# Mask biases straight from the raw mask words, and blocked rows told by the sum of the biases

## The chip, the cores and the metric

The kernel runs on one core of a Trainium2 chip. Times are microseconds on the device, of the slowest core, which here is the only one. Three runs of the kernel before were timed, and one more execution was recorded by the profiler.

## What is computed

Three attention blocks run one after the other over a batch of 8 sequences of 256 tokens with 256 features and 16 heads of 16 features.

```
# block 0: self attention over x;  block 1: x attends to ctx, then a feed-forward pair
x = x + mha(x, x, ...sW..., mask0)          # scores = where(mask, scores, -1e9); softmax; @ v; @ Wo + bo
x = x + mha(x, ctx, ...cW..., mask1)
x = x + relu(x @ W1 + b1) @ W2 + b2
# block 2: x attends to ctx, mask2 == 1 is blocked, then a layer norm
scores = where(mask2 == 1, -1e9, scores)
out = softmax(scores) @ v @ W_O.T + x
return layernorm(out) * gamma + beta
```

A row of scores whose keys are all blocked gives the same weight to every key, since all its scores are then the same constant. Such rows occur: mask0 blocks the valid tokens of a sequence. The masks of blocks 0 and 1 are bytes, in which 0 blocks; the mask of block 2 is 32-bit words, in which 1 blocks.

## The kernel before

**Tiling.** One unit of work is one sequence in one block: 24 units, 8 in each of the stages 0, 1 and 2. All activations lie with features on the 128 partitions, in two halves. The scores are made twice. `scores` (L461) makes them with queries on the partitions, so that VectorE can add `bias` and take each query's maximum (`row_max`, L704, one custom instruction per half of the queries). `scores_less_max` (L486) makes them with keys on the partitions, minus the maxima; it begins with a matmul that lays `bias_c` into PSUM (L496), and ScalarE then takes the exponential (`exp`, L890). So the mask is needed twice: `bias` with queries on the partitions, and `bias_a` (copied to `bias_c` by `hand_over`, L874) with keys on them.

**Pipeline.** The order of the work is written out by hand. A step handles five units at once, each in another phase: `a` (two units ahead: masks and projections of q, k, v), `b` (one ahead: scores and row maxima), `c` and `c_before` (exponentials and the product with v) and `d` (two behind: normalising, output projection, and for stage 1 the feed-forward pair, for stage 2 the layer norm). A step has 16 slots, k = 0 to 15, one for each head, and the table `AT` (L46) says in which slot an engine does what besides its heads. Each engine runs its own list in order, and semaphores join the lists: `reached(engine, semaphore, unit, per, count, back)` (L82) makes an engine wait until an earlier unit's event.

**The mask's way.** SyncE loads both layouts of a mask into `raw32` (`load_mask`, L307). VectorE makes `allow` from them (`set_allow`, L643, slot 12 of the step before). In slot 3 TensorE counts each query's allowed keys (`count_keys`, L416: two matmuls with a matrix of ones, L423, and four matmuls of two columns each, L426). VectorE makes `some` and `some_big` of the counts (`set_some`, L653, slot 3), `none` and `bias` (`set_bias`, L663, slot 4) and `bias_a` (`set_bias_a`, L674, slot 6). `take_q` (L685, slot 4) multiplies q by `some`, which makes q zero in rows with all keys blocked.

**What lies around it.** `count_keys` writes the PSUM bank `ps_d[1]`. The same bank takes the turned sums of unit `d` (`turn_sums`, L518, slot 0), which `normalise` (L721) reads in slots 0 and 1, one half of the queries in each. So the counting waits for both halves (`normed`, L421). `turn_ctx` (L528, slot 2) turns the normalised half rows and waits for them too. `turn_max` (L475, slot 2) turns the maxima of unit `c`. On TensorE the list of slot 2 is: `turn_max`, `scores` slot 2, `scores_less_max`, `turn_ctx`; the counting opens slot 3. `scores` for slot k waits until `row_max` of slot k-2 is done (L466). Queries and keys go through memory: `write_stacks` (L316) and `read_stacks` (L331) of SyncE write `q_img` and `k_img` and read them back as the stacks from which the next step's scores are made.

Of the kernel before, what the change touches and what calls it, by code (L numbers as in the profile page):

```python
# [49 lines left out]
    "act_max_hi": 1, "dve_max_lo": 2, "act_hand_over": 4, "dve_allow": 12, "pe_count": 3, "dve_masks": (3, 4, 6),  # L50
# [4 lines left out]
BIG = 1.0e30  # L55
# [93 lines left out]
def build(nc, t):  # L149
    ctx = ExitStack()  # L150
    with ctx:
# [35 lines left out]
        allow = sb("allow", [P, 2, HALVES, TOKENS], BF16)  # L187
        some = sb("some", [P, TOKENS], BF16)
        none = sb("none", [P, TOKENS], BF16)
        some_big = sb("some_big", [P, HALVES])  # L190
# [60 lines left out]
        allow_set, some_set, none_set, big_set = sem("allow_set"), sem("some_set"), sem("none_set"), sem("big_set")  # L251
# [9 lines left out]
        guess, seen_set = sem("guess"), sem("seen_set")  # L261
# [25 lines left out]
        def _(sp):  # L287
# [19 lines left out]
            def load_mask(a):  # L307

                reached(sp, allow_set, a, 2, 2, back=1)
# [103 lines left out]
        def _(pe):  # L413
            mm = nc.tensor.matmul

            def count_keys(a):  # L416

                reached(pe, allow_set, a, 2, 1)
                reached(pe, some_set, a, 1, 1, back=1)
                reached(pe, big_set, a, 1, 1, back=1)  # L420
                reached(pe, normed, a, 2, 2, back=4)  # L421
                for k in range(HALVES):
                    mm(ps_d[1][:, 0:TOKENS], ones[:], allow[:, 0, k, :], start=(k == 0), stop=(k == HALVES - 1))  # L423
                for q in range(HALVES):
                    for k in range(HALVES):
                        last = mm(ps_d[1][:, TOKENS + 2 * q:TOKENS + 2 * q + 2], allow[:, 0, k, q * P:(q + 1) * P],  # L426
                                  ones[:, 0:2], start=(k == 0), stop=(k == HALVES - 1))
                last.then_inc(count_mm, 1)
# [107 lines left out]
            def project_out(d):  # L536
                reached(pe, ctx_out, d, 1, 1)
                if d.u_min + 4 < UNITS:
                    reached(pe, some_set, d, 1, 5)
                    reached(pe, big_set, d, 1, 5)  # L540
# [45 lines left out]
            def step(a, b, c, c_before, d):  # L586
                for k in range(HEADS):
# [4 lines left out]
                    if a.valid and k == AT["pe_count"]:  # L592
                        count_keys(a)
# [38 lines left out]
        def _(dve):  # L632
# [10 lines left out]
            def set_allow(a):  # L643
# [3 lines left out]
                reached(dve, bias_set, a, 2, 2, back=1)  # L647
                raw, blocked = (raw32, 1.0) if a.stage == 2 else (raw8, 0.0)
                for o in range(2):
                    nc.vector.tensor_scalar(allow[:, o], raw[:, o], blocked, None,  # L650
                                            ALU.not_equal).then_inc(allow_set, 1)

            def set_some(a):  # L653
# [3 lines left out]
                reached(dve, bias_a_set, a, 1, 1, back=1)  # L657
# [449 lines left out]
```

## Time and profile before

| what | value |
|---|---|
| three timed runs, us | 833.5, 832.59, 826.08 (median 832.59) |
| the profiled execution, first to last instruction, us | 829.1 |
| granted TensorE clock, mean share of full speed | 0.959 |
| busy, us: TensorE matmuls, weight loads | 738.0, 602.2 |
| busy, us: VectorE, ScalarE, GpSimd | 508.0, 387.6, 150.9 |
| chain that ended last, share of the span: TensorE, DMA, SyncE's queue, VectorE | 67%, 15%, 5%, 4% |

The profile gives the profiled execution one time, its span of 829.1 us, which lies between the timed runs, 3.5 us under their median. In it a step of the pipeline is most often 26 to 29 us long, and 38.6 to 38.7 us where unit `d` is of stage 1 (so between 379 and 650 us). Engine names in the rows: PE is TensorE's matmuls, PEld its weight loads, DVE is VectorE, ACT ScalarE, POOL GpSimd, SPq SyncE's queue. A row of a timeline gives the start, the duration, the engine, the line in the kernel, the operation, out<-in, shape and how many; in brackets the idle time before it and what ended it.

### The profile page before, as it was taken

Reading aid. Unit: us, or ns where it says so; the run is one execution under the profiler, and the core shown is the slowest. Engines: PE = TensorE matmul, PEld = TensorE weight load, DVE = VectorE, ACT = ScalarE, POOL = GpSimd, SP = SyncE. Lnnn points to the kernel's source line nnn. Section 1 sums busy time; section 2 is a strip of 40 time slices with the busy share of each in tenths; the row PEclk is TensorE's granted clock in tenths of the full one; section 3 lists DMA queues with packets and bytes.
Section 4 is the critical chain, followed back from the end, with each engine's and each line's share of the span. In section 5 each row is a group of like instructions: output and inputs, shape, how many; then the busy total and the mean of one; then the engine's idle time right before and its main releaser. Section 6 shows DMA issues by size and latency. Waiting matters only on the chain.

```text
span 829.1 us, 18349 instructions
## 1 busy us (share of the span) xinstructions
PE 738.0 (89%) x5568; PEld 602.2 (73%) x5568; DVE 508.0 (61%) x2089; ACT 387.6 (47%) x764; POOL 150.9 (18%) x208
## 2 busy tenths in 40 slices
PE   2468949989799899999999999999999999999973
PEld 2356837877687677788888888888888877877752
DVE  5276827877667777737373645455464688777532
ACT  1424625565445555535353535444443555544630
POOL 3111501141211111202021111111010223230111
PEclk9969969999989999999999999999999999999995
DMA  3645654545665546625162535343352556554001
GB/s 101 168 139 156 171 164 145 164 131 174 198 190 167 182 132 181 162 83 158 68 177 65 174 88 161 84 150 109 122 141 90 167 159 185 174 150 130 30 26 38
DMA packets 103314, 113.10 MB, mean 136 GB/s; under 512 B 17296, under 2 KB 83856, under 8 KB 103152
## 3 DMA queue, kind: packets, MB, share of 16 engines
q1 hardware_dynamic: 99936, 106.73, 44.1%
q10 hardware_dynamic: 2464, 3.08, 1.2%
q0 software_dynamic: 848, 2.50, 0.8%
q8 instruction: 30, 0.49, 0.3%
q14 instruction: 36, 0.29, 0.1%
HBM read 67.45 MB, written 44.83 MB: 135 GB/s over the span
## 4 chain that ended last, share of the span: by engine, by line
PE 67%; DMA 15%; SPq 5%; DVE 4%; issue 4%; ACT 3%; POOL 2%; ACTq 0%; DVEq 0%; POOLq 0%
PE ps_a L436 12%; DMA k_img<-k_parts 10%; PE ps_s L470 9%; PE ps_t L498 7%; PE ps_t L496 7%; PE ps_o L513 7%; PE ps_d L581 7%; PE ps_d L570 7%; DMA q_stack<-q_img 4%; PE ps_d L545 3%; SPq L327 3%; SPq L346 2%; PE ps_d L552 2%; PE ps_d L532 1%; PE ps_d L524 1%
## 5 line engine op out<-in xcount | busy, mean ns | idle before, releaser
L713 DVE CUSTOM_DVE_ANT_0 ps_s<-ps_s,bias 128x256 f32<-128x256 f32 x768 | 305.8, 449 | 130.6 <-PE ps_s L470 130.3
L896 ACT ACTIVATE probs<-ps_t 128x512 f32<-128x512 f32 x384 | 226.0, 598 | 253.7 <-PE ps_t L498 248.8
L498 PE MATMUL ps_t<-q_stack,k_stack 100*128 100x256 f32 x768 | 229.7, 383 | 0.0
L470 PE MATMUL ps_s<-k_stack,q_stack 96*128 96x256 f32 x768 | 181.2, 321 | 51.4 <-DMA q_stack<-q_img 46.3
L470 PEld LDWEIGHTS ps_s<-k_stack,q_stack 96*128 96x128 f32 x768 | 125.8, 200 | 81.7 <-DMA q_stack<-q_img 29.7
L498 PEld LDWEIGHTS ps_t<-q_stack,k_stack 100*128 100x128 f32 x768 | 154.1, 201 | 10.4
L496 PE MATMUL ps_t<-bias_c,ident 128*128 128x512 bf16 x384 | 152.6, 397 | 1.1 <-ACT probs L896 1.0
L713 DVE DVE_READ_ACCUMULATOR2_ANT mx<- 128x1 f32 x768 | 107.4, 140 | 0.0
L513 PE MATMUL ps_o<-probs,v_c 128*32 128x256 f32 x1536 | 102.8, 385 | 0.0
L988 POOL TENSOR_TENSOR xq_parts<-xq,xq_parts 128x512 fp32r<-128x512 f32 x24 | 30.5, 1271 | 293.7 <-ACT xq_parts L856 248.1
L993 POOL TENSOR_TENSOR q_parts<-qf,q_parts 128x512 fp32r<-128x512 f32 x24 | 30.5, 1271 | 218.2 <-ACT q_parts L861 218.2
L513 PEld LDWEIGHTS ps_o<-probs,v_c 128*32 128x32 f32 x1536 | 40.1, 109 | 29.7
L581 PE MATMUL ps_d<-hid,w 128*128 128x256 f32 x256 | 58.7, 382 | 1.7 <-ACT hid L914 1.7
L570 PE MATMUL ps_d<-res,w 128*128 128x256 f32 x256 | 60.0, 382 | 0.0
L914 ACT ACTIVATE hid<-ps_d,b 128x256 f32<-128x256 f32 x64 | 26.8, 470 | 58.4 <-PE ps_d L570 58.4
L581 PEld LDWEIGHTS ps_d<-hid,w 128*128 128x128 f32 x256 | 47.4, 190 | 9.2 <-ACT hid L914 3.4
L496 PEld LDWEIGHTS ps_t<-bias_c,ident 128*128 128x128 bf16 x384 | 37.8, 98 | 21.3 <-ACT probs L896 4.1
L570 PEld LDWEIGHTS ps_d<-res,w 128*128 128x128 f32 x256 | 46.9, 190 | 8.8 <-issue 3.3
L436 PEld LDWEIGHTS ps_a<-xq_parts,wq 128*128 128x128 f32 x288 | 39.9, 210 | 14.2 <-issue 11.8
L436 PE MATMUL ps_a<-xq_parts,wq 128*128 128x256 f32 x288 | 44.7, 310 | 5.4 <-POOL xq_parts L988 5.4
L998 POOL TENSOR_TENSOR k_parts<-kf,k_parts 128x512 fp32r<-128x512 f32 x24 | 30.6, 1276 | 78.4 <-ACT k_parts L865 78.4
L750 DVE SCALAR_TENSOR_TENSOR res<-ps_d,b,res 128x256 f32<-128x256 f32 x16 | 7.7, 484 | 50.2 <-PE ps_d L581 50.2
(96 smaller groups left out, 832.7 us busy)
## 6 DMA issues: line engine op xcount, KB each, us to landing
q_img<-q_parts SPq DMA_DIRECT2D x72, 256.0 KB
k_img<-k_parts SPq DMA_DIRECT2D x72, 256.0 KB
k_stack<-k_img SPq DMA_DIRECT2D x96, 144.0 KB, 3.1
q_stack<-q_img SPq DMA_DIRECT2D x96, 144.0 KB, 3.3
k_stack<-k_img SPq DMA_DIRECT2D x48, 96.0 KB, 2.3
q_stack<-q_img SPq DMA_DIRECT2D x48, 96.0 KB, 2.3
x_wait<-res SPq DMA_DIRECT2D x16, 256.0 KB, 2.1
xq<-x_wait SPq DMA_DIRECT2D x16, 256.0 KB, 3.4
```

What stands on the lines that cost most here:

```text
L436: last = mm(ps_a[:, m * TOKENS:(m + 1) * TOKENS], stationary[:, left, k, m * P:(m + 1) * P], moving[:, right, k, :], start=(i == 0), stop= ...
L470: last = mm(ps_s[slot % 2][:, q * TOKENS:(q + 1) * TOKENS], q_stack[b.p][0:STACK_ROWS, slot // 2, q * P:(q + 1) * P], k_stack[b.p][0:STACK ...
L496: mm(ps_t[slot % 2][:], ident16[:], bias_c[c.p][:], start=True, stop=False, skip_group_check=True)
L498: last = mm(ps_t[slot % 2][:, k * TOKENS:(k + 1) * TOKENS], k_stack[c.p][0:MAX_ROWS, head_of(slot), k * P:(k + 1) * P], q_stack[c.p][0:MAX ...
L513: last = mm(ps_o[32 * j:32 * j + 32, (g % 2) * TOKENS:(g % 2 + 1) * TOKENS], v_c[c.p][:, k, 4 * g + j, :], probs[:, g % 2, j, k * TOKENS:( ...
L570: last = mm(ps_d[m2 % 2][:, m * TOKENS:(m + 1) * TOKENS], w1[:, k, o:o + P], res[d.p][:, k, :], start=(k == 0), stop=(k == HALVES - 1))
L581: last = mm(ps_d[m][:, 0:TOKENS], w2[:, k, m * P:(m + 1) * P], hid[:, k, :], start=(k == 0), stop=(k == HIDDEN // P - 1))
L713: nc.vector.tensor_tensor_reduce(at, at, bias[b.p][:, q], 1.0, -HUGE, ALU.add, ALU.max, mx[b.p][:, q, h:h + 1]).then_inc(max_set, 1)
L896: nc.scalar.activation(probs[:, slot // 4 % 2, slot % 4], ps_t[slot % 2][:], ACT.Exp, scale=SCALE).then_inc(exp_done, 1)
L988: nc.gpsimd.tensor_tensor(parts[:, 1], x[a.p][:], parts[:, 0].bitcast(F32), ALU.subtract).then_inc(x_lo, 2 if a.stage == 0 else 1)
L993: nc.gpsimd.tensor_tensor(q_parts[:, 1], qf[:], q_parts[:, 0].bitcast(F32), ALU.subtract).then_inc(q_lo, 1)
L998: nc.gpsimd.tensor_tensor(k_parts[:, 1], kf[:], k_parts[:, 0].bitcast(F32), ALU.subtract).then_inc(k_lo, 1)
```

## The change

Blocked entries are always -2^100 instead of -1e30 scaled by whether the row has any allowed key. Each bias is then one instruction from the raw words (compare, then multiply). `allow`, `none` and `some_big` go. The biases with keys on the partitions are first made in `keys`, one buffer (`set_keys`, slot 12 of the step before), and TensorE sums them over the keys: a sum of -256 x 2^100 tells a row with all keys blocked, which `some` marks with 0 (`set_some`). `take_q` now also waits for `some`. `bias_a` becomes a plain copy of `keys`. The four two-column matmuls go. The counting and `some` move from slot 3 to slot 2, `bias` from slot 4 to slot 1. On TensorE the counting now stands behind `turn_max` and ahead of `scores` of slot 2, with the same wait for both halves of `normed`. On VectorE `set_bias` stands behind the second `normalise` and ahead of `row_max` of slot 1; `set_some` stands behind `max_lo` and ahead of `row_max` of slot 2. The load of the next mask waits for `keys` and for `bias` of the unit before, instead of for `allow`.

```diff
@@ -47,12 +47,13 @@
     "pe_turn_sums": 0, "dve_normalise": (0, 1), "pe_turn_ctx": 2, "act_take_ctx": 3, "pe_project_out": 5,
     "dve_residual": 6, "dve_norm": 5, "pool_rstd": 13, "dve_norm_out": (13, 14, 15), "pe_hidden": (10, 10, 11, 12),
     "act_relu": (9, 9, 11, 11), "pe_ffn_out": (13, 13, 14, 14), "dve_ffn_residual": (13, 14), "pe_turn_max": 2,
-    "act_max_hi": 1, "dve_max_lo": 2, "act_hand_over": 4, "dve_allow": 12, "pe_count": 3, "dve_masks": (3, 4, 6),
+    "act_max_hi": 1, "dve_max_lo": 2, "act_hand_over": 4, "dve_keys": 12, "dve_bias": 1, "pe_count": 2, "dve_some": 2, "dve_bias_a": 6,
     "pe_q": 4, "dve_take_q": 4, "act_part_q": 5, "pool_lo_q": 8, "pe_k": 6, "act_take_k": 6, "act_part_k": 7,
     "pool_lo_k": 8, "pe_v": 10, "dve_take_v": 10, "act_x_hi": 0, "pool_x_lo": 0,
 }
 SCALE = HEAD ** -0.5
-BIG = 1.0e30
+BIG = 2.0 ** 100
+ALL_BLOCKED = -TOKENS * BIG
 HUGE = 3.0e38
 EPS = 1e-5
 NEWTON = 3
...
@@ -306,7 +305,9 @@
 
             def load_mask(a):
 
-                reached(sp, allow_set, a, 2, 2, back=1)
+                reached(sp, keys_set, a, 1, 1, back=1)
+                apart(sp, sp_passed)
+                reached(sp, bias_set, a, 1, 1, back=1)
                 apart(sp, sp_passed)
                 raw = raw32 if a.stage == 2 else raw_words
                 for o in range(2):
...
@@ -413,18 +414,13 @@
         def _(pe):
             mm = nc.tensor.matmul
 
-            def count_keys(a):
-
-                reached(pe, allow_set, a, 2, 1)
+            def count_blocked(a):
+
+                reached(pe, keys_set, a, 1, 1)
                 reached(pe, some_set, a, 1, 1, back=1)
-                reached(pe, big_set, a, 1, 1, back=1)
                 reached(pe, normed, a, 2, 2, back=4)
                 for k in range(HALVES):
-                    mm(ps_d[1][:, 0:TOKENS], ones[:], allow[:, 0, k, :], start=(k == 0), stop=(k == HALVES - 1))
-                for q in range(HALVES):
-                    for k in range(HALVES):
-                        last = mm(ps_d[1][:, TOKENS + 2 * q:TOKENS + 2 * q + 2], allow[:, 0, k, q * P:(q + 1) * P],
-                                  ones[:, 0:2], start=(k == 0), stop=(k == HALVES - 1))
+                    last = mm(ps_d[1][:, 0:TOKENS], ones[:], keys[:, k, :], start=(k == 0), stop=(k == HALVES - 1))
                 last.then_inc(count_mm, 1)
 
 
...
@@ -537,7 +533,6 @@
                 reached(pe, ctx_out, d, 1, 1)
                 if d.u_min + 4 < UNITS:
                     reached(pe, some_set, d, 1, 5)
-                    reached(pe, big_set, d, 1, 5)
                 w_out = wo[d.stage]
                 if d.stage < 2:
                     for m in range(HALVES):
...
@@ -640,50 +635,38 @@
             nc.vector.tensor_copy(ident16[:], ident[:]).then_inc(signs_set, 1)
             dve.wait_ge(const_set, 4)
 
-            def set_allow(a):
+            def blocked_bias(out, a, o):
+
+                raw, blocked = (raw32, 1.0) if a.stage == 2 else (raw8, 0.0)
+                return nc.vector.tensor_scalar(out, raw[:, o], blocked, -BIG, ALU.is_equal, ALU.mult)
+
+            def set_keys(a):
                 landed(dve, mask_ready, a, 32)
                 reached(dve, count_mm, a, 1, 1, back=1)
                 reached(dve, bias_a_set, a, 1, 1, back=1)
-                reached(dve, bias_set, a, 2, 2, back=1)
-                raw, blocked = (raw32, 1.0) if a.stage == 2 else (raw8, 0.0)
-                for o in range(2):
-                    nc.vector.tensor_scalar(allow[:, o], raw[:, o], blocked, None,
-                                            ALU.not_equal).then_inc(allow_set, 1)
+                blocked_bias(keys[:], a, 0).then_inc(keys_set, 1)
+
+            def set_bias(a):
+
+                reached(dve, max_set, a, 2 * HEADS, 2 * HEADS, back=2)
+                blocked_bias(bias[a.p][:], a, 1).then_inc(bias_set, 1)
 
             def set_some(a):
 
                 reached(dve, count_mm, a, 1, 1)
                 reached(dve, q_out, a, 2, 2, back=1)
-                reached(dve, bias_a_set, a, 1, 1, back=1)
-                nc.vector.tensor_scalar(some[:], ps_d[1][:, 0:TOKENS], 1.0, None, ALU.min).then_inc(some_set, 1)
-                nc.vector.tensor_scalar(
-                    some_big[:], ps_d[1][:, TOKENS:TOKENS + 4].rearrange("p (q two) -> p q two", two=2)[:, :, 0],
-                    1.0, BIG, ALU.min, ALU.mult).then_inc(big_set, 1)
-
-            def set_bias(a):
-
-                reached(dve, some_set, a, 1, 1)
-                nc.vector.tensor_scalar(none[:], some[:], -1.0, 1.0, ALU.mult, ALU.add).then_inc(none_set, 1)
-                reached(dve, big_set, a, 1, 1)
-                reached(dve, allow_set, a, 2, 2)
-                reached(dve, max_set, a, 2 * HEADS, 2 * HEADS, back=2)
-                for q in range(HALVES):
-                    nc.vector.tensor_scalar(bias[a.p][:, q], allow[:, 1, q], some_big[:, q:q + 1],
-                                            some_big[:, q:q + 1], ALU.mult, ALU.subtract).then_inc(bias_set, 1)
+                nc.vector.tensor_scalar(some[:], ps_d[1][:, 0:TOKENS], ALL_BLOCKED, None, ALU.not_equal
+                                        ).then_inc(some_set, 1)
 
             def set_bias_a(a):
 
-                reached(dve, none_set, a, 1, 1)
+                reached(dve, keys_set, a, 1, 1)
                 reached(dve, handed, a, 2, 2, back=2)
-
-                nc.vector.tensor_tensor(bias_a[a.p][:], allow[:, 0], none[:, None, :].broadcast_to([P, HALVES, TOKENS]),
-                                        ALU.max).then_inc(seen_set, 1)
-                reached(dve, seen_set, a, 1, 1)
-                nc.vector.tensor_scalar(bias_a[a.p][:], bias_a[a.p][:], BIG, -BIG, ALU.mult, ALU.add
-                                        ).then_inc(bias_a_set, 1)
+                nc.vector.tensor_copy(bias_a[a.p][:], keys[:]).then_inc(bias_a_set, 1)
 
             def take_q(a):
                 reached(dve, q_mm, a, 1, 1)
+                reached(dve, some_set, a, 1, 1)
                 reached(dve, q_lo, a, 1, 1, back=1)
                 for m in range(HALVES):
                     nc.vector.scalar_tensor_tensor(out=qf[:, m], in0=ps_a[:, m * TOKENS:(m + 1) * TOKENS],
...
@@ -704,7 +687,7 @@
             def row_max(b, slot):
                 reached(dve, s_mm, b, HEADS, slot + 1)
                 if slot == 0:
-                    reached(dve, bias_set, b, 2, 2)
+                    reached(dve, bias_set, b, 1, 1)
                     reached(dve, m_turned, b, 1, 1, back=2)
                 h = head_of(slot)
                 apart(dve, dve_passed)
...
@@ -803,13 +786,16 @@
                     for q in range(HALVES):
                         if d.valid and k == AT["dve_normalise"][q]:
                             normalise(d, q)
-                    if a_next.valid and k == AT["dve_allow"]:
-                        set_allow(a_next)
+                    if a_next.valid and k == AT["dve_keys"]:
+                        set_keys(a_next)
                     if c.valid and k == AT["dve_max_lo"]:
                         max_lo(c)
-                    for part, set_part in enumerate((set_some, set_bias, set_bias_a)):
-                        if a.valid and k == AT["dve_masks"][part]:
-                            set_part(a)
+                    if a.valid and k == AT["dve_bias"]:
+                        set_bias(a)
+                    if a.valid and k == AT["dve_some"]:
+                        set_some(a)
+                    if a.valid and k == AT["dve_bias_a"]:
+                        set_bias_a(a)
                     if a.valid and k == AT["dve_take_q"]:
                         take_q(a)
                     if a.valid and k == AT["dve_take_v"]:
```

## Rows read from the trace of the kernel before

**Rows 1.** The profile page's chain of waits, shares of the span by line:
```profile
PE ps_a L436 12%; DMA k_img<-k_parts 10%; PE ps_s L470 9%; PE ps_t L498 7%; PE ps_t L496 7%; PE ps_o L513 7%; PE ps_d L581 7%; PE ps_d L570 7%; DMA q_stack<-q_img 4%; PE ps_d L545 3%; SPq L327 3%; SPq L346 2%; PE ps_d L552 2%; PE ps_d L532 1%; PE ps_d L524 1%
```

**Rows 2.** Two stretches: us, busy us of PE, PEld, DVE, ACT, POOL; clock, DMA, GB/s:
```profile
379.00:650.00 271.00, 268.96 (x1908) 223.87 (x1907) 144.31 (x598) 124.40 (x261) 35.44 (x28) 1.00 0.41 121
286.00:289.50 3.50, 3.50 (x20) 3.01 (x17) 2.56 (x13) 1.85 (x4) 0.00 (x0) 0.51 1.05 275
```

**Rows 3.** Chain of waits from 327 to 338 us: start, us, what:
```profile
327.69 6.28 DMA k_img<-k_parts
...
337.88 0.35 PE ps_s L470
```

**Rows 4.** Timeline of TensorE's matmuls, step that begins at 376 us:
```profile
377.73 0.38 PE L483 MATMUL ps_a<-ident,mx 128*16 128x128 f32 x2
378.13 0.51 PE L470 MATMUL ps_s<-k_stack,q_stack 96*128 96x256 f32 x2
...
379.38 0.38 PE L423 MATMUL ps_d<-allow,ones 128*128 128x256 bf16 x2
379.60 0.24 PE L426 MATMUL ps_d<-ones,allow 128*128 128x2 bf16 x4
379.70 0.48 PE L470 MATMUL ps_s<-k_stack,q_stack 96*128 96x256 f32 x2
```

**Rows 5.** Timeline of TensorE's weight loads, the same step:
```profile
378.13 0.30 PEld L470 LDWEIGHTS ps_s<-k_stack,q_stack 96*128 96x128 f32 x2 [0.30 <-DVE mx L713]
378.47 0.10 PEld L496 LDWEIGHTS ps_t<-bias_c,ident 128*128 128x128 bf16 x1
...
379.49 0.26 PEld L426 LDWEIGHTS ps_d<-ones,allow 128*128 128x128 bf16 x4
379.68 0.30 PEld L470 LDWEIGHTS ps_s<-k_stack,q_stack 96*128 96x128 f32 x2
```

**Rows 6.** Timeline of VectorE, the same step:
```profile
377.93 0.14 DVE L713 DVE_READ_ACCUMULATOR2_ANT mx<- 128x1 f32 x1
...
378.29 0.42 DVE L731 TENSOR_TENSOR hid<-ps_d,rcp 128x256 f32<-128x256 f32 x1
...
379.35 0.14 DVE L713 DVE_READ_ACCUMULATOR2_ANT mx<- 128x1 f32 x1
```

**Rows 7.** Timeline of VectorE, the step that begins at 494 us:
```profile
493.89 0.14 DVE L713 DVE_READ_ACCUMULATOR2_ANT mx<- 128x1 f32 x1
...
494.18 0.42 DVE L731 TENSOR_TENSOR hid<-ps_d,rcp 128x256 f32<-128x256 f32 x1
```

**Rows 8.** The same instruction L731 on VectorE, step at 117 us:
```profile
117.96 0.42 DVE L731 TENSOR_TENSOR hid<-ps_d,rcp 128x256 f32<-128x256 f32 x1
```

**Rows 9.** Timeline of TensorE's matmuls, the steps at 117 and 170 us:
```profile
118.71 0.63 PE L483 MATMUL ps_a<-ident,mx 128*16 128x128 f32 x2
...
176.85 2.07 PE L436 MATMUL ps_a<-xq_parts,wq 128*128 128x256 f32 x8 [1.96 <-POOL xq_parts L988]
```

**Rows 10.** Timeline of VectorE, the step that begins at 338 us:
```profile
344.68 0.88 DVE L689 SCALAR_TENSOR_TENSOR qf<-ps_a,cols,some 128x256 f32<-128x256 f32 x2 [1.06 <-PE ps_a L436]
...
346.96 1.16 DVE L679 TENSOR_TENSOR bias_a<-allow,none 128x512 bf16<-128x512 bf16 x1
...
349.66 0.43 DVE L713 CUSTOM_DVE_ANT_0 ps_s<-ps_s,bias 128x256 f32<-128x256 f32 x1 [1.21 <-PE ps_s L470]
```

**Rows 11.** All of one line: engine, operation, count, ns min/median/max, first and last start:
```profile
L650 DVE TENSOR_SCALAR allow<-raw x48: 416/420/426, 9.4 to 720.5; 128x512 bf16<-128x512 uint8 x32, 128x512 bf16<-128x512 int32 x16
L679 DVE TENSOR_TENSOR bias_a<-allow,none x24: 417/1158/1433, 17.8 to 740.1; 128x512 bf16<-128x512 bf16 x24
```

**Rows 12.** Timeline of GpSimd, the step that begins at 376 us:
```profile
376.90 1.28 POOL L988 TENSOR_TENSOR xkv_parts<-xkv,xkv_parts 128x512 fp32r<-128x512 f32 x1
```

**Rows 13.** Timeline of TensorE's weight loads, the steps at 284 and 727 us:
```profile
284.34 0.30 PEld L470 LDWEIGHTS ps_s<-k_stack,q_stack 96*128 96x128 f32 x2 [2.54 <-issue]
...
727.58 0.30 PEld L470 LDWEIGHTS ps_s<-k_stack,q_stack 96*128 96x128 f32 x2 [2.06 <-issue]
```

More of the change, by code:

```diff
@@ L186, in build @@
         raw8 = raw32[:].bitcast(U8)[:, :, :, 0:TOKENS]
-        allow = sb("allow", [P, 2, HALVES, TOKENS], BF16)
+        keys = sb("keys", [P, HALVES, TOKENS], BF16)
         some = sb("some", [P, TOKENS], BF16)
-        none = sb("none", [P, TOKENS], BF16)
-        some_big = sb("some_big", [P, HALVES])
         bias = two("bias", [P, HALVES, TOKENS], BF16)
@@ L250, in build @@
         hid_mm, ffn_mm = sem("hid_mm"), sem("ffn_mm")
-        allow_set, some_set, none_set, big_set = sem("allow_set"), sem("some_set"), sem("none_set"), sem("big_set")
+        keys_set, some_set = sem("keys_set"), sem("some_set")
         bias_a_set, bias_set, q_out, v_out = sem("bias_a_set"), sem("bias_set"), sem("q_out"), sem("v_out")
@@ L260, in build @@
         dve_passed, pool_passed, sp_passed = sem("dve_passed"), sem("pool_passed"), sem("sp_passed")
-        guess, seen_set = sem("guess"), sem("seen_set")
+        guess = sem("guess")
         FIRST, LATE = 5, 4 * (STAGES - 1) + 2 + 1 + 2
@@ L592, in step @@
                     if a.valid and k == AT["pe_count"]:
-                        count_keys(a)
+                        count_blocked(a)
                     if a.valid and k == AT["pe_q"]:
@@ L794, in first_allow @@
             def first_allow():
-                set_allow(Unit(0, 0, 0))
+                set_keys(Unit(0, 0, 0))
                 for i, c in enumerate("qkv"):
```

## The prediction

> **What bounds the kernel now.** I read the chain of waits first. It runs mostly over TensorE lines, with the write of `k_img` as its largest other part [rows 1]. The busy time by stretch then tells two kinds of step apart. From 379 to 650 us, where unit `d` is in stage 1, TensorE's matmuls fill 268.96 of 271.00 us at full clock [rows 2]: eight steps that TensorE alone bounds. In the shorter steps the chain in order of time shows the loop through memory: the write of `k_img` (6.28 us), its read back, then `scores` at 337.88 [rows 3]; the `k_img` of the next unit is made of what TensorE projects in slot 6 of that step. So in both kinds TensorE's first slots are on the path: in the long steps because nothing is free, in the short ones because slots 0 to 6 end in the projection of k.
>
> Next I read slot 2 of one step on TensorE and VectorE. `turn_max` starts at 377.73; `scores` of slot 2 follows at 378.13 [rows 4] after 0.30 us of idling for a row maximum [rows 5], which ended at 377.93 + 0.14 = 378.07 [rows 6]. So a semaphore takes about 0.06 us. The second normalising multiply of unit `d` ends at 378.29 + 0.42 = 378.71 [rows 6], 0.64 us after that maximum, and nothing on TensorE waits for it yet: the first to ask is `turn_ctx`, behind the other matmuls of slot 2.
>
> **The counting moves ahead of `scores` of slot 2, and its wait moves with it.** It needs both halves of `normed`, and TensorE's list now holds it right behind `turn_max`. TensorE could start it at about 377.9 but is released at 378.71 + 0.06 = 378.77. Before, `scores` of slot 2 went at 378.13. What is queued behind the wait is the whole list: `scores` of slots 2 and 3, the exponentials' matmuls, the projections. The added stall is the distance from maximum to multiply, 0.64 us. Going through the step starts in the same way, I find 20 in which units `a` and `d` both exist. In 11 the distance is 0.63 or 0.64; in seven it is 0.57, as at 494.18 + 0.42 minus 493.89 + 0.14 [rows 7]; in two the multiply ends first, as at 117.96 + 0.42 = 118.38 [rows 8] against `turn_max` at 118.71 [rows 9]. Of the 18 stalled, one gives the stall back: it is the step where TensorE waits 1.96 us at 176.85 for GpSimd before projecting q [rows 9]. Left are 10 x 0.64 + 7 x 0.57 = 10.4 us, on the path.
>
> The trace shows that a waiting matmul holds those behind it: the load for the bias matmul (L496, 378.47) needs nothing, yet goes only after the delayed load of `scores` at 378.13 [rows 5]. The Trainium skill, "TensorE: Matmul & The Clock Gate", section "Architectural detail: the array is 16× 32×32, not 1× 128×128", says that TensorE's queue can pull weight loads ahead of matmuls in flight. By that the loads of slot 2 would be ready when the count ends, and at 0.15 us a load (two take 0.30 [rows 5]) the sum would fall by 17 x 0.15 = 2.6 us; the row shows no load run ahead of a semaphore wait, so I go by the row.
>
> **The four two-column matmuls go.** Matmul starts give 379.70 - 379.60 = 0.10 us [rows 4], weight loads 379.68 - 379.49 = 0.19 [rows 5]. They are on TensorE's list, so I take the middle, 0.145, between the two readings: 17 x 0.145 = 2.5 in the stalled steps, 7 x 0.145 = 1.0 in the other countings, 3.5 together; bounds 2.4 and 4.6.
>
> **VectorE's list.** It loses the second `allow`, `none`, `some_big`, one `bias` instruction and one of the two for `bias_a`. I cost that at nothing: after the old `bias` work VectorE waits 1.06 us for TensorE before `take_q`, and after `bias_a` (1.16) another 1.21 us [rows 10]. TensorE is what it waits for, so shorter work only lengthens these waits; the same holds in slot 12.
>
> New is `set_bias` ahead of `row_max` of slot 1. The nearest row is one `allow` from the same raw data, 0.42 us [rows 11]; far up is `bias_a` beside GpSimd, 1.43 [rows 11]; below nothing it can't be, since it is added. I take 0.42, because GpSimd's instruction ended at 376.90 + 1.28 = 378.18 [rows 12], before this place at 378.71. It moves the end of slot 1's maxima from 379.35 + 0.14 = 379.49 [rows 6] to about 379.9. TensorE asks for them at `scores` of slot 3: 378.77 plus two counts of 0.11, plus what lies from 378.13 to 379.38 today [rows 4], about 380.2. So 0.3 us of cover; at 1.43 the cover is gone and each step pays 0.7 more, which I leave to the range. `max_lo` is 0.4 later too, and with it SyncE's way over `m_img` to `write_stacks`; `k_img` behind it waits for a TensorE that is 0.5 later, so that stays covered. `set_some` finds its count done and takes what it took.
>
> **Waits added elsewhere.** SyncE's `load_mask` waits for `bias` of this step; in its list it stands behind `pass_max`, which waits for `max_lo`, one VectorE slot later than `bias`. Behind it are `read_stacks` and `write_stacks`, which therefore don't feel it. `take_q` waits for `some`, made earlier on its own engine. The copy for `bias_a` and the one `keys` are shorter than what they replace.
>
> **Sum.** 10.4 - 3.5 = +6.9 us on the profiled execution's 829.1: 836.0; by the bounds of the matmuls +5.8 to +8.0. The median of the timed runs is 3.5 above that execution, so the forecast is 832.6 + 6.9 = 839.5.
>
> **The rivals.**
>
> *The clock falls too.* In the short steps TensorE already idles 1 to 2 us before `scores` of slot 0, at six places without losing its clock: the longest is 2.06 us at 727.58. After 2.54 us at 284.34 [rows 13] the granted clock was 0.51 from 286.0 to 289.5 [rows 2], the lower level, 1.2 GHz. The new stall follows such idling by about 1.5 us. Where it tips the clock, 3.5 us at half speed cost 1.7; three of six places make +5.1, that is 844.6; all six, 849.7. For it speaks how near 2.06 is to 2.54; against it, that matmuls lie between the two waits.
>
> *Only the long steps pay.* If the short steps have slack that I don't see (a transfer that ends when it will), the stall counts in eight: 8 x 0.60 - 3.5 = +1.3, about 834. Against it: the chain passes through the early slots of the short steps without a gap.
>
> *Not slower: the normalising is done before TensorE asks.* That is the case in two of 20 steps [rows 8, 9], and decides where the second multiply ends before `turn_max` has. It would need VectorE's first slots to come 0.8 us earlier against TensorE. What VectorE loses lies in slots 3 to 12, so it could help only by carrying over. Then only the saved matmuls are left: -3.5, to 829; with the end of the row maxima no longer holding `scores` of slot 2 (0.30 [rows 5] in 18 steps) up to -8.9, to 823.7.
>
> **How the numbers follow.** Forecast 0.58, clock 0.15, long steps only 0.13, not slower 0.14. One per cent, about what a measurement here can tell from no change, is 8.3 us: under 824.3 or over 840.9. The forecast's own range, +5.8 to +8.0 with the median's uncertainty of some 3 us, is 835 to 844; two fifths of it lie over 840.9 (0.23), and nearly all of the clock's case (0.14): slower 0.37. Faster is a third of the last rival, 0.05. The rest, 0.58, is within. The range takes in the lighter part of both outer cases: 829 to 846.
>
> **What would show it.** After: an idle time of about 0.9 us before the count's weight loads, released by VectorE's L731 successor, in 18 steps; long steps of 39.1 instead of 38.6 us; no idle time before `scores` of slot 2. `set_bias` at 0.42 us, and `scores` of slot 3 not waiting for a row maximum. Wrong would be a count that starts within 0.2 us of `turn_max`, long steps that stay at 38.6, or a clock that falls at new places.

## The result, and the profile after

The changed kernel takes 837.86 us (median of 15 runs, 834.99 to 842.15) against 832.59 us before; the ratio is 1.0083 [1.0057, 1.0109], that is +6.9 us [4.7, 9.1] on 832.6. The ratio is taken over fast runs alone; the two medians differ by less, 5.3 us, which lies inside its interval. So the kernel is slower, by less than the one per cent that the forecast named as its bound for "no change". The profiled execution of the changed kernel spans 839.3 us, and its own time is 841.43 us, near the top of the 15 runs.

Busy times after, from the first part of the page (engine, busy us, share of the span, instructions):

```profile
PE 736.0 (88%) x5472; PEld 597.1 (71%) x5472; DVE 482.5 (57%) x1969; ACT 389.1 (46%) x764; POOL 151.0 (18%) x208
```

VectorE has 25.5 us less to do (508.0 before) and the kernel is slower all the same: VectorE was not what the work waited for. The busy time by stretch shows the first trace of the cost, in the stretch of [rows 2] (columns as there):

```profile
379.00:650.00 271.00, 265.41 (x1865) 220.68 (x1865) 134.50 (x553) 122.37 (x255) 34.11 (x27) 1.00 0.41 119
286.00:289.50 3.50, 3.50 (x37) 2.63 (x36) 2.81 (x14) 2.36 (x7) 0.00 (x0) 1.00 0.99 267
```

At the same full clock TensorE's matmuls now fill 265.41 us of 271.00 instead of 268.96, so 5.6 us of holes have come where there were 2.0. TensorE's matmuls at the start of the step that answers to [rows 4] show the hole, and how long the step is:

```profile
375.93 0.48 PE L466 MATMUL ps_s<-k_stack,q_stack 96*128 96x256 f32 x2
...
377.44 0.38 PE L479 MATMUL ps_a<-ident,mx 128*16 128x128 f32 x2
378.48 0.39 PE L423 MATMUL ps_d<-keys,ones 128*128 128x256 bf16 x2 [0.66 <-DVE hid L714]
378.62 0.48 PE L466 MATMUL ps_s<-k_stack,q_stack 96*128 96x256 f32 x2
...
414.94 0.48 PE L466 MATMUL ps_s<-k_stack,q_stack 96*128 96x256 f32 x2
```

The step lasts 414.94 - 375.93 = 39.01 us; before it was 38.62. All eight long steps together took 309.11 us before (from 337.88 to 646.99 us; the first of them, 38.33 us, lies ahead of the stretch of [rows 2], which holds seven whole ones) and take 312.15 us now: +3.0 us. After `turn_max` (L479) TensorE stands still for VectorE's L714, the normalising multiply, and then begins the counting (L423). The weight loads of the same step say it with less in between, and VectorE's list names the moment:

```profile
377.33 0.20 PEld L479 LDWEIGHTS ps_a<-ident,mx 128*16 128x16 f32 x2
378.47 0.11 PEld L423 LDWEIGHTS ps_d<-keys,ones 128*128 128x128 bf16 x2 [0.94 <-DVE hid L714]
378.60 0.30 PEld L466 LDWEIGHTS ps_s<-k_stack,q_stack 96*128 96x128 f32 x2
...
379.75 0.30 PEld L466 LDWEIGHTS ps_s<-k_stack,q_stack 96*128 96x128 f32 x2
```

```profile
377.63 0.14 DVE L696 DVE_READ_ACCUMULATOR2_ANT mx<- 128x1 f32 x1
...
377.99 0.42 DVE L714 TENSOR_TENSOR hid<-ps_d,rcp 128x256 f32<-128x256 f32 x1
378.33 0.42 DVE L641 TENSOR_SCALAR bias<-raw 128x512 bf16<-128x512 uint8 x1
...
379.39 0.14 DVE L696 DVE_READ_ACCUMULATOR2_ANT mx<- 128x1 f32 x1
```

The multiply ends at 377.99 + 0.42 = 378.41, and 0.06 us later the loads go. The row maximum that `scores` of slot 2 used to wait for ended 0.64 us earlier, at 377.77; that wait (0.30 us in [rows 5]) has vanished behind the new one. `set_bias` takes 0.42 us and moves the maxima of slot 1 to 379.53, while `scores` of slot 3 go at 379.75 without waiting.

### The profile page after: what moved, and what is told of

It is laid out like the page before. It is cut to its first block, busy times and chain, and to the rows that moved or that the text cites. A ratio compares the mean times of both kernels' runs of the same rounds, so it can differ in the third digit from the quotient of the medians.

```text
span 839.3 us, 17989 instructions
## 1 busy us (share of the span) xinstructions
PE 736.0 (88%) x5472; PEld 597.1 (71%) x5472; DVE 482.5 (57%) x1969; ACT 389.1 (46%) x764; POOL 151.0 (18%) x208
## 4 chain that ended last, share of the span: by engine, by line
PE 61%; DMA 16%; SPq 6%; DVE 6%; issue 5%; ACT 3%; POOL 2%; ACTq 0%; DVEq 0%; POOLq 0%
DMA k_img<-k_parts 11%; PE ps_a L432 11%; PE ps_s L466 7%; PE ps_d L576 7%; PE ps_d L565 7%; PE ps_o L509 7%; PE ps_t L494 6%; PE ps_t L492 6%; DMA q_stack<-q_img 4%; SPq L328 4%; PE ps_d L540 3%; SPq L347 3%; PE ps_d L547 2%; DVE ps_s L696 2%; PE ps_d L528 1%
```

## The experiments

**How they are read.** One number is sharper than the total: the length of a long step, from the first `scores` matmul of one unit to that of the next, with TensorE full and the clock at 1.00. I give it for the step at about 376 us and the step at about 530 us; most of the long steps beside them agree with one of the two within 0.03 us. In g3, h3 and h4 single long steps are up to 0.4 us longer than the others. The ratios to the kernel before carry plus or minus 0.3 to 0.5%, some 2.5 to 4 us. Each kernel's edit is given against the changed kernel, unless it says otherwise.

| kernel | long steps, us | ratio to the kernel before |
|---|---|---|
| before | 38.62, 38.73 | 1 |
| changed | 39.01, 39.07 | 1.0083 [1.0057, 1.0109] |
| e1_count3 | 38.85, 38.90 | 1.0037 [1.0012, 1.0063] |
| e2_count3_bias4 | 38.51, 38.57 | 1.0008 [0.9975, 1.0040] |
| e3_bias4 | 39.01, 39.06 | 1.0091 [1.0057, 1.0124] |
| e4_before_count2 | 39.19, 39.23 | 1.0075 [1.0043, 1.0108] |
| f1_stall_long | 39.02, 39.06 | 1.0063 [1.0033, 1.0092] |
| f2_stall_short | 38.52, 38.57 | 1.0023 [0.9991, 1.0054] |
| f3_four_back | 38.66, 38.77 | 1.0018 [0.9988, 1.0048] |
| g3_normalise_later | 39.23, 38.84 | 1.0044 [1.0018, 1.0071] |
| h1_half | 38.51, 38.55 | 1.0018 [0.9992, 1.0045] |
| h2_half_02 | 38.24, 38.36 | 1.0019 [0.9989, 1.0049] |
| h3_half_22 | 38.33, 38.31 | 1.0115 [1.0076, 1.0154] |
| h4_max_lo_first | 38.58, 38.31 | 1.0110 [1.0063, 1.0157] |

**Which of the moved pieces costs? (e1 to e4)** The theory was that of the prediction: the counting's wait for the second multiply, ahead of `scores` of slot 2, is the cost. e1 puts the counting back to its place behind slot 2; e2 puts `set_bias` back to slot 4 as well; e3 puts back `set_bias` alone; e4 is the kernel before with the counting alone moved up.

```diff
e1  -"dve_bias": 1, "pe_count": 2, "dve_some": 2     +"dve_bias": 1, "pe_count": 3, "dve_some": 3
e2  -"dve_bias": 1, "pe_count": 2, "dve_some": 2     +"dve_bias": 4, "pe_count": 3, "dve_some": 3
e3  -"dve_bias": 1                                   +"dve_bias": 4
e4 (against the kernel before)  -"pe_count": 3       +"pe_count": 2
```

e1_count3: 

> The changed kernel with the counting and `some` put back to slot 3 (set_bias stays in slot 1, ahead of the second row_max). Theory A, the wait of the count for the second normalise is what costs: the stall ahead of scores of slot 2 goes, scores of slot 2 again follows the first row maximum. But then set_bias (0.42 us) lies on the way to scores of slot 3: its row maxima end 0.34 us later than before, about 1.1 us after the normalise, and TensorE asks at about 0.8 after it; so a wait of about 0.3 us appears ahead of scores of slot 3. Long steps 38.67 + 0.3 - 0.15 = 38.8 us; ratio to the kernel before about 1.003, some 4 us under the changed kernel. Theory B, the time went to the place of set_bias: no gain over the changed kernel, ratio 1.008. Theory C, it is the clock and the transfers and not the list of TensorE: ratio 1.008 too, with long steps at 38.7.

e2_count3_bias4: 

> The changed kernel with the counting and `some` back in slot 3 and the bias in slot 4, as in the kernel before; the single-instruction biases and the two-matmul count stay. Theory A: both the stall ahead of scores of slot 2 and the cover question of set_bias are gone, and the four matmuls are saved: 0.10 to 0.19 us a step, long steps 38.5, ratio 0.994 to 0.998. Theory B (set_bias's place alone): ratio about 0.996 as well, but then it has to be well under the run with the bias in slot 1. Theory C (clock and transfers): ratio 1.00 to 1.008.

e3_bias4: 

> The changed kernel with the bias in slot 4 and the counting still in slot 2. Theory A: set_bias was covered by the stall, so nothing changes: ratio 1.008, long steps 39.05. Theory B: the gain of the bias's place shows, ratio about 0.996 to 1.002.

e4_before_count2: 

> The kernel before with one number changed: the counting in slot 2 instead of 3, its six matmuls and all of VectorE's list as before. Theory A: the full stall without the saved matmuls, +0.45 to 0.64 a step in 18 steps, long steps 39.1 to 39.3, ratio 1.010 to 1.014, over the changed kernel. Theories B and C: ratio 1.00.

e3 equals the changed kernel to 0.01 us a step: with the stall in place, `set_bias` in slot 1 costs nothing. e2 takes the stall away too and falls 0.50 us a step, and its total goes back to that of the kernel before. e4 has nothing of the change but the place of the counting, and has its whole loss: +0.57 and +0.50 us a step. So the counting at its new place is the cause; whether by its wait or by the place itself, h1 tells below. e4 still has the four two-column matmuls, and is 0.17 to 0.18 us a step longer than e3; f3 below isolates their price. Two ratios missed what was expected, though the long steps did not: e4 came to 1.0075 where 1.010 to 1.014 was expected, e2 to 1.0008 where 0.994 to 0.998 was. Both had counted on the short steps as well. The weight loads of e4:

```profile
381.80 0.11 PEld L423 LDWEIGHTS ps_d<-allow,ones 128*128 128x128 bf16 x2 [0.94 <-DVE hid L731]
381.93 0.26 PEld L426 LDWEIGHTS ps_d<-ones,allow 128*128 128x128 bf16 x4
382.12 0.30 PEld L470 LDWEIGHTS ps_s<-k_stack,q_stack 96*128 96x128 f32 x2
```

The idle time of 0.94 us is the changed kernel's, here released by L731. From the first of the four to `scores` there are 0.19 us.

e1 shows what the stall had covered. Its weight loads:

```profile
375.49 0.30 PEld L466 LDWEIGHTS ps_s<-k_stack,q_stack 96*128 96x128 f32 x2 [0.30 <-DVE mx L696]
...
376.63 0.21 PEld L423 LDWEIGHTS ps_d<-keys,ones 128*128 128x128 bf16 x2
377.25 0.30 PEld L466 LDWEIGHTS ps_s<-k_stack,q_stack 96*128 96x128 f32 x2 [0.40 <-DVE mx L696]
```

The wait ahead of slot 2 is again the 0.30 us of [rows 5], but `scores` of slot 3 now wait 0.40 us for a row maximum that stands behind `set_bias`. Against e2 a step costs 0.34 us more.

**Do the short steps pay, and what do the four matmuls cost? (f1 to f3)** All three are e2 with one thing added: f1 has the counting ahead of `scores` only where unit `d` is in stage 1 (the long steps), f2 in all other steps, f3 has the four two-column matmuls back.

```diff
f1  -if a.valid and k == AT["pe_count"]:   +if a.valid and k == (2 if (d.valid and d.stage == 1) else 3):
f2  -if a.valid and k == AT["pe_count"]:   +if a.valid and k == (2 if not (d.valid and d.stage == 1) else 3):
f3  +for q in range(HALVES):
    +    for k in range(HALVES):
    +        last = mm(ps_d[1][:, TOKENS + 2 * q:TOKENS + 2 * q + 2], keys[:, k, q * P:(q + 1) * P], ones[:, 0:2], ...)
```

f1_stall_long: 

> The changed kernel with the bias in slot 4 and the counting (and `some`) in slot 2 only in the long steps, those with unit d in stage 1; in all others in slot 3. So the stall of the count stands in eight steps alone. If every step pays its stall (theory A): long steps 39.05 us as in the changed kernel, that is 8 x 0.5 = 4 us over the version with the counting in slot 3 everywhere, ratio to the kernel before about 1.005. If only the long steps pay (rival D: short steps have slack towards the transfers): the full ratio of the version with the counting in slot 2 everywhere, about 1.009.

f2_stall_short: 

> The complement: the counting in slot 2 in the short steps alone, in slot 3 in the long ones (38.55 us). Theory A: some ten stalled short steps pay 0.3 to 0.5 us each, 3 to 5 us over the version with slot 3 everywhere, ratio about 1.004 to 1.007. Rival D: nothing, ratio 1.000 to 1.002.

f3_four_back: 

> The version with the counting in slot 3 and the bias in slot 4, with the four two-column matmuls put back behind the two of the counting (their result is not used). It tells the price of these four matmuls: by matmul starts 0.10 us a step, by weight loads 0.19. Long steps 38.55 + 0.10 = 38.65 or + 0.19 = 38.74; over 24 countings 2.4 to 4.6 us, ratio 1.003 to 1.006 by theory A's accounting; if the row maxima and not TensorE's list hold scores of slot 3 there, less than 0.10.

The long steps are as they should be in each: those of the changed kernel in f1, those of e2 in f2. f1 is 0.55% over e2, f2 0.15%; with the two intervals put together that is +4.6 us (give or take 3.6) for eight stalled long steps and +1.2 us (give or take 3.8) for the stalls in the short ones. The long steps alone account for 8 x 0.50 = 4.0. So the totals fit long steps that pay in full, and short steps that pay less than their number suggests (f2's profiled execution has ten stalled ones); whether nothing or half, these intervals don't tell. Both ratios lie between what the two theories asked for. f3's long steps are 0.15 and 0.20 us longer than e2's, the price of the four matmuls for the second time; the total moves by +0.1% only (0.8 us, within what it is uncertain by), where 24 x 0.17 would be 4, and the ratio of 1.0018 is under the expected 1.003 to 1.006.

**Where could the normalising go? (g3)** e2 with both multiplies one slot later, with `turn_ctx` and the counting behind them and `set_bias` in slot 3. The edit is against e2.

```diff
-"dve_normalise": (0, 1), "pe_turn_ctx": 2, ... "dve_bias": 4, "pe_count": 3, "dve_some": 3
+"dve_normalise": (1, 2), "pe_turn_ctx": 3, ... "dve_bias": 3, "pe_count": 4, "dve_some": 4
```

g3_normalise_later: 

> What the reading of slots 0 to 3 points to: the changed kernel's arithmetic, with the two normalising steps one slot later (slots 1 and 2, each behind a row maximum that TensorE waits for), the turn of their result in slot 3, the counting and `some` in slot 4 ahead of the projection of q, the bias in slot 3. The 0.30 us that scores of slot 2 waits for the first row maximum in long steps goes, and so does the wait of the count. Theory A: long steps 38.55 - 0.30 - 0.05 = 38.2, short ones unchanged or 0.1 shorter; 3 to 5 us under the version with slot 3, ratio 0.992 to 0.997. If what costs is elsewhere (transfers, clock): ratio 1.00.

A miss: the steps are not shorter but 0.27 to 0.35 us longer than e2's in six of eight, and 0.62 and 0.72 in the first two (the second is the 39.23 of the table). TensorE's weight loads and VectorE in one step:

```profile
570.80 0.30 PEld L466 LDWEIGHTS ps_s<-k_stack,q_stack 96*128 96x128 f32 x2
...
572.15 0.30 PEld L466 LDWEIGHTS ps_s<-k_stack,q_stack 96*128 96x128 f32 x2 [0.58 <-DVE mx L696]
```

```profile
570.90 0.42 DVE L714 TENSOR_TENSOR hid<-ps_d,rcp 128x256 f32<-128x256 f32 x1
...
571.96 0.14 DVE L696 DVE_READ_ACCUMULATOR2_ANT mx<- 128x1 f32 x1
```

`scores` of slot 2 no longer wait, but those of slot 3 wait 0.58 us for the maximum that ended at 571.96 + 0.14 = 572.10, because a normalising still stands ahead of it. From the first row maximum of this step (569.88) to 573.98 VectorE's list has no idle time, so a wait taken away at one row maximum comes back at the next.

**The counting ahead of `scores` without its wait (h1, h2).** The counting overwrites the PSUM bank of only one half of the queries. In h1, which is e3 otherwise, that half is normalised first and the counting waits for it alone. h2 is h1 with the other half in slot 2, `turn_ctx` and `some` in slot 3.

```diff
-reached(pe, normed, a, 2, 2, back=4)
+reached(pe, normed, a, 2, 1, back=4)
-reached(dve, rcp_set, d, 2, q + 1)
+reached(dve, rcp_set, d, 2, HALVES - q)
-if d.valid and k == AT["dve_normalise"][q]: normalise(d, q)
+if d.valid and k == AT["dve_normalise"][turn]: normalise(d, HALVES - 1 - turn)
h2 also  -"dve_normalise": (0, 1), "pe_turn_ctx": 2, ... "dve_some": 2
         +"dve_normalise": (0, 2), "pe_turn_ctx": 3, ... "dve_some": 3
```

h1_half: 

> The changed kernel with set_bias in slot 4 (the kernel whose long steps are 39.03 us) and two more edits: the half of unit d whose PSUM bank the counting reuses is normalised first, and the counting, still in slot 2 ahead of scores, waits for that half alone. Theory A (the wait for the second normalising multiply is what the change costs, not the counting's place): no idle time is left before the count's loads; scores of slot 2 wait for the row maximum of slot 0 again (0.3 to 0.4 us), and the count lies in that idle time; from scores slot 0 to scores slot 3 at most 3.4 us instead of 3.85 to 3.89; long steps 38.35 to 38.55; ratio to the kernel before 0.997 to 1.002. Rival (the counting ahead of scores costs by its place, whatever it waits for): long steps 39.0, ratio 1.006 to 1.011.

h2_half_02: 

> As the run with the half normalised first, and the other half is normalised in slot 2 instead of 1, turn_ctx and some go to slot 3. Theory A with VectorE's list as the limit of slots 0 to 3: the row maximum of slot 1 comes 0.7 us earlier, scores of slot 3 wait for nothing, and the one idle time that stays is that before scores of slot 2, in which the count lies: long steps 38.3 to 38.4, ratio 0.994 to 0.999. Rival (a wait that is taken away comes back at the next row maximum, as where both multiplies went one slot later and the long steps grew from 38.55 to 38.85): long steps 38.6 to 38.9 with an idle time of 0.3 to 0.6 us before scores of slot 3 or 4, ratio 1.001 to 1.005.

The weight loads of h1:

```profile
377.61 0.20 PEld L479 LDWEIGHTS ps_a<-ident,mx 128*16 128x16 f32 x2
377.83 0.20 PEld L423 LDWEIGHTS ps_d<-keys,ones 128*128 128x128 bf16 x2
378.11 0.30 PEld L466 LDWEIGHTS ps_s<-k_stack,q_stack 96*128 96x128 f32 x2
...
379.53 0.30 PEld L466 LDWEIGHTS ps_s<-k_stack,q_stack 96*128 96x128 f32 x2 [0.24 <-DVE mx L696]
```

The counting stands where the change put it, waits for nothing, and fills the time in which `scores` of slot 2 used to wait. The long steps are 0.50 us shorter than e3's and the loss is gone. This decides it: the wait was the cost, not the place. What the move saved in slot 2 comes back as 0.24 us ahead of slot 3, as in g3. In h2 that wait is gone too (the last of these loads has no idle time ahead of it; it also comes sooner because `turn_ctx` now stands behind it):

```profile
374.50 0.20 PEld L423 LDWEIGHTS ps_d<-keys,ones 128*128 128x128 bf16 x2
374.78 0.30 PEld L466 LDWEIGHTS ps_s<-k_stack,q_stack 96*128 96x128 f32 x2
...
375.54 0.30 PEld L466 LDWEIGHTS ps_s<-k_stack,q_stack 96*128 96x128 f32 x2
```

Its long steps are the shortest so far, 0.37 to 0.38 us under those of the kernel before, about as expected. Its total, 1.0019, is over the expected 0.994 to 0.999 and no better than h1's: eight steps that are 0.37 us shorter are 3 us, at the edge of what the ratio can show, and the short steps gave nothing visible on top.

**A last pair that went wrong (h3, h4).** Both start from h1. h3 normalises both halves in slot 2 and moves the counting and `turn_ctx` to slot 4, the output projection from slot 5 to 6 and what follows it by one. h4 is h3 with `max_lo` ahead of the normalisings.

```diff
-"dve_normalise": (0, 1), "pe_turn_ctx": 2, "act_take_ctx": 3, "pe_project_out": 5, "dve_residual": 6, "dve_norm": 5
+"dve_normalise": (2, 2), "pe_turn_ctx": 4, "act_take_ctx": 4, "pe_project_out": 6, "dve_residual": 7, "dve_norm": 6
-"pe_count": 2, "dve_some": 2
+"pe_count": 4, "dve_some": 4
h4 also: max_lo(c) ahead of normalise(d, ...) in VectorE's slot
```

h3_half_22: 

> Both halves normalised in slot 2, behind the row maxima of slots 0 and 1, the one that the counting waits for first; counting and some in slot 4, turn_ctx and take_ctx in slot 4, the output projection in slot 6. Theory A with VectorE's list as the limit of slots 0 to 3: neither scores of slot 2 nor those of slot 3 wait, since VectorE now normalises while TensorE has the products with v and the projection of q to do: from scores slot 0 to scores slot 3 2.4 to 2.6 us, long steps 38.1 to 38.25, ratio 0.991 to 0.997 (less than 24 times the 0.5 us, since the short steps paid little in the runs so far). Rival (the wait comes back at the row maxima of slots 2 and 3): long steps 38.5 or more with idle time before scores of slot 4 or 5, ratio 0.999 to 1.004.

h4_max_lo_first: 

> As the run with both halves normalised in slot 2, counting in slot 4 and the output projection in slot 6, which was slower than the kernel before (1.0115) although its long steps had shrunk to 38.31 us; here max_lo stands ahead of the two normalisings in VectorE's slot 2 instead of behind them. Theory M (max_lo, which came some 0.4 to 0.7 us later, held the maxima's way through m_img to q_stack, so that the first scores_less_max of a unit waited for memory in the short steps and in the last ones): max_lo ends about 2.8 us after scores of slot 0 instead of 4.0, no idle time of TensorE before the bias matmul that is released by the read of m_img, the work behind the last unit's scores 75 to 78 us instead of 83, long steps still 38.3; ratio 0.994 to 1.003. Rival N (the cost is that of turn_ctx, take_ctx, projection and residual one slot later, the maxima have nothing to do with it): ratio 1.008 to 1.015, the last part still over 81 us.

Most long steps came to 38.3 us, shorter than before but not the 38.1 to 38.25 that h3 was expected to reach, and both kernels are some 1.1% slower than before, where h3 was expected to be faster. The idle time is one that no other kernel here has: TensorE's first matmuls of a unit's `scores_less_max` wait for the maxima read back from `m_img`, as the load for a bias matmul at 712.18 in h4 (2.48 us, after the read issued at 709.35). In h4's profiled execution TensorE's matmuls idle 5.0 us in this way, at three places. My theory for h4 was that `max_lo` came too late; it fell, since h4 has it early and stays at 1.011. The work behind the last unit's first `scores` takes 82.0 us there and 83.1 in h3, against 75.2 to 79.7 in all the other kernels. SyncE's list in the step that begins at 699.65 us in h4 shows what moved, beside the same step of h2, which begins at 695.61. First h4, then h2 (start, us, queue, line, operation):

```profile
700.58 0.40 SPq L377 DMA_DIRECT2D out<-res  x1
...
704.74 0.96 SPq L357 DMA_DIRECT2D m_img<-m_parts  x2
709.35 0.25 SPq L363 DMA_DIRECT2D q_stack<-m_img  x1
```

```profile
694.77 0.40 SPq L377 DMA_DIRECT2D out<-res  x1
...
699.00 0.96 SPq L357 DMA_DIRECT2D m_img<-m_parts  x2
703.21 0.25 SPq L363 DMA_DIRECT2D q_stack<-m_img  x1
```

In h2 the result of unit `d` is stored 0.84 us before the step begins, in h4 0.93 us after it; everything behind the store in SyncE's list, the write of `m_img` among it, is 1.7 us later (5.1 us into the step instead of 3.4). The output projection in slot 6 stands behind the projection of k, and VectorE starts the layer norm (L741) 13.1 to 17.5 us into h4's four steps in which unit `a` and a unit `d` of stage 2 run together, instead of 10.6 to 10.9 in h2's. That this delay makes up all of the 9 us I have not shown: no run put the projection back alone. What the rows do show is that with this edit the store, and all that stands behind it in another engine's queue, came later.

## Why the prediction was right, and where its steps missed

**The cause was right.** The wait for the second multiply, the 0.06 us of its semaphore, the order on TensorE's list and the idle time of 0.9 us (0.94) came as told; e4 and h1 show it from both sides. The number, 839.5 us against 837.86 and +6.9 us against +6.9 us, is nearer than its parts deserve: of the forecast's +6.9 us the eight long steps held 3.7, of the measured +6.9 they hold 3.0, and where the other 3.9 lie no run tells clearly (f2 gives +1.2 us for the stalls of the short steps, give or take 3.8). That the totals agree is in part luck, and by the medians the kernel lost 5.3 us.

**The stall in a long step was sized too large.** The step said that the stall adds the whole distance from maximum to multiply, 0.64 or 0.57 us. Measured without the saved matmuls (e4 against before) it is 0.57 and 0.50. The missing 0.07 us are about what is given back behind the wait: the two count loads, released together, take 0.11 us in all (the rows at 378.47, x2), and `scores` follow 0.13 us after the first, where the two matmuls of the count took 0.22 us in the stream (379.38 to 379.60 in [rows 4]). I had let the counting cost the same in both places.

**The four matmuls were worth 0.17 us, not 0.145.** e4 against e3 and f3 against e2 agree. The reading by weight loads (0.19, [rows 5]) was a little nearer than the middle of the two, and the reading by matmul starts (0.10) was too low. Together the long steps grew by 0.39 and 0.34 us where the two terms made 0.495 and 0.425: +3.0 us in eight steps instead of +3.7.

**The short steps.** Forecast was a stall in 18 of 20 steps. In the profiled execution there were 15: the eight long ones (0.67 us between loads in the first, 0.94 to 1.00 in the others) and seven short ones (0.63 to 1.02). In the five others the counting's loads went 0.08 us behind those of `turn_max`, as at 736.8 us. The busy time around these five places in the changed kernel (the clock is the third figure from the end):

```profile
117.00:119.50 2.50, 2.50 (x14) 1.99 (x12) 2.21 (x10) 1.74 (x4) 0.00 (x0) 0.59 0.82 246
199.00:202.00 3.00, 3.00 (x19) 2.48 (x18) 2.71 (x12) 2.02 (x5) 0.00 (x0) 0.67 1.05 262
229.00:232.00 3.00, 3.00 (x15) 2.43 (x14) 2.73 (x13) 1.92 (x4) 0.00 (x0) 0.55 1.13 272
312.00:314.50 2.50, 2.50 (x15) 2.08 (x15) 2.18 (x9) 1.68 (x4) 0.00 (x0) 0.68 1.10 284
736.00:738.00 2.00, 2.00 (x11) 1.55 (x10) 1.74 (x7) 1.26 (x4) 0.00 (x0) 0.50 0.88 222
```

With the granted clock at 0.50, the level of 1.2 GHz, or falling or rising between that and 2.4 GHz within the stretch, TensorE's first two slots take long enough for VectorE to be done. In 14 of the 15 stalled steps it was 1.00 over the first 3.5 us. That is the mechanism of the rival "not slower", in single steps. The step "the chain passes through the early slots of the short steps without a gap" was too strict: f2 gives +1.2 us for all short stalls, f3 and h2 don't show the short steps' share of what they add or take away. The rival "only the long steps pay" is thus nearer to the truth of the short steps than I gave it credit for, though its price was too low: it took the whole 3.5 us of saved matmuls off, and in e2 and h1, which have those savings and no stall, the total is not under that of the kernel before (1.0008 and 1.0018, where -3.5 us would be 0.9958). Part of that saving lies in short steps that don't pay it out. With the long steps' part alone, 8 x 0.17 = 1.4 us, it would be 0.998; the 2 to 3 us that are left stay unexplained, about as much as the ratios are uncertain by.

**The clock.** Falls came at new places, as that rival said (four stretches of the changed kernel, in all of which the kernel before was at 1.00):

```profile
197.00:204.00 7.00, 6.65 (x45) 5.15 (x46) 4.92 (x21) 3.56 (x8) 0.00 (x0) 0.76 0.86 228
310.00:317.00 7.00, 6.87 (x47) 5.41 (x48) 4.83 (x21) 3.82 (x9) 0.00 (x0) 0.76 0.84 214
678.00:683.00 5.00, 4.86 (x26) 3.85 (x24) 4.08 (x18) 2.52 (x5) 0.00 (x0) 0.66 1.04 274
732.50:741.00 8.50, 7.14 (x36) 6.02 (x40) 4.98 (x21) 2.69 (x6) 0.80 (x1) 0.60 0.61 150
```

Two of before are gone: 286.0 to 289.5 us is at 1.00 now (0.51 in [rows 2]), and so is 176.0 to 184.0 (0.79 before). The sum did not move: the mean granted clock is 0.959 in both profiled executions, and 0.958 in the middle of the changed kernel's runs, against 0.956 to 0.958 for the kernel before in the rounds of the later runs. So the rival fell as a cost, though its sign in the trace was there: a list of places in one execution says nothing on the clock's mean. (The places with 1 to 2.06 us of idling ahead of `scores` of slot 0 and no loss of clock were seven, not six.)

**What was costed at nothing held.** 25.5 us less work on VectorE bought nothing: e2 has it without the stall, and is not faster than the kernel before. `set_bias` took 0.42 us (in the middle of 24), and `scores` of slot 3 did not wait; e3 shows that its place costs nothing in the changed kernel, e1 that this held only under the cover of the stall, as the prediction said by its 0.3 us of cover. Past its end the price was 0.34 us a step.

**The loads behind the wait.** "TensorE: Matmul & The Clock Gate" in the Trainium skill, section "Architectural detail: the array is 16× 32×32, not 1× 128×128", says that TensorE's queue can pull weight loads ahead of matmuls in flight. In the trace the loads of `scores` (378.60), whose own row maximum had ended at 377.77, go 0.13 us after the count's (378.47) and not in the idle time ahead of them; none was pulled past the semaphore wait, and the 2.6 us that the rule would have given back did not show as early loads.

## What to carry to other kernels

Where a step is moved up on an in-order engine, look for the end of what it waits for on the other engine's list at the new place; the work saved by the step (0.17 us here) is small beside a wait that then stands ahead of everything (0.5 us). Ask next whether it needs all it waits for: here one half of the normalising was enough, and ordering that half first (h1) took the loss away without moving the step back. Where the other engine's list has no idle time over a few slots, a wait that is removed can come back at the next hand-over (g3, h1), and a move of one slot can delay a store and what is queued behind it (h4): judge such edits by the total, not by the step that they were made for.

## What the runs showed of the hardware that I had not expected

- Two 128x128 bf16 weight loads that a wait had held back take 0.11 us together, and the next loads follow 0.13 us after the first of them (378.47 and 378.60 in the changed kernel); the same two take 0.20 us in a stream (377.83 in h1).
- VectorE makes a bias of 128x512 from bytes or from 32-bit words in the same time, 0.42 us, with two operations in one instruction; in the two instances that lie beside a GpSimd instruction (at 12.78 and 171.01 us) making `bias` took 1.49 and 1.32 us. The plain copy that replaced the two instructions for `bias_a` takes 0.28 to 0.30 us in the five instances that have no GpSimd instruction beside them and 0.77 to 1.06 in the 19 others. All of the two lines (engine, operation, count, ns min/median/max, first and last start):

```profile
L641 DVE TENSOR_SCALAR bias<-raw x24: 416/417/1489, 12.8 to 736.3; 128x512 bf16<-128x512 uint8 x16, 128x512 bf16<-128x512 int32 x8
```

```profile
L665 DVE COPY bias_a<-keys x24: 283/1033/1055, 17.9 to 749.1; 128x512 bf16<-128x512 bf16 x24
```
